# A coupled recurrence beside a mixture of experts: eight coupling matmuls of two widths in place of twelve

### What is the reference?

```python
def derivative(q, p, drive):
    i_couple = tanh(q) @ coupling.T
    dq = q - q**3 / 3 - p + drive + i_couple + bias
    dp = EPSILON * (q + ALPHA - BETA * p)
    return dq, dp
# each of 32 steps: four derivatives, each at a point that the one before gives
q = clip(q + DT / 6 * (dq1 + 2*dq2 + 2*dq3 + dq4), -20, 20)
# feed-forward on the trace of q, 1024 tokens of 256
shared = (silu(x @ ws_gate) * (x @ ws_up)) @ ws_down
combine = top 4 of softmax(x @ router_w), normalised
hmid = silu(einsum("th,ehi->eti", x, w_gate)) * einsum("th,ehi->eti", x, w_up)
out = x_in + shared + einsum("eti,te,eih->th", hmid, combine, w_down)
```

### What does the change do?

The high and the low tanh become neighbours in one buffer. The high coupling weights then multiply both in one matmul of 64 columns, whose result lies in two accumulators, and the low weights multiply the high tanh in a matmul of 32 columns: eight matmuls a stage. VectorE first adds the second accumulator to the other terms (base_less), then the first. The four stores of a chunk's output are issued one after each of the next transposes, not together. GpSimd's preparation is cut into two functions with the same order after the first step. The planner has other constants, and so gives another order of the feed-forward work; seven weight pieces are split wholly on VectorE where there were five. With TH_ON_VECTOR at 0 its branch is never taken.

```diff
-        th_hi = sb("th_hi", [P, NH, B], F16)
-        th_lo = sb("th_lo", [P, NH, B], F16)
+        th_both = sb("th_both", [P, NH, 2, B], F16)
+        th_hi, th_lo = th_both[:, :, 0, :], th_both[:, :, 1, :]
+        base_less = sb("base_less", [P, NH, B])
...
-        ps_coupled = ps_scan[:, 0:SW].rearrange("p (n b) -> p n b", n=NH)
+        ps_coupled = ps_scan[:, 0:2 * SW].rearrange("p (n two b) -> p n two b", n=NH, two=2)
...
-                        out.append((n + DOWN_AGE, 0.324, ready, ("down", f, g, i)))
+                        out.append((n + (TAIL_DOWN_AGE if tail[0] else DOWN_AGE), 0.324, ready, ("down", f, g, i)))
...
-                    clock["tensor"] = max(clock["tensor"], t + span + COUPLE_AT) + 0.31
+                    clock["tensor"] = max(clock["tensor"], t + span + COUPLE_AT) + 0.22
...
-        LENGTHS, LENGTH_BY_K = [1.834, 2.243, 2.163, 2.086], [0.221, -0.0, -0.069, -0.14]
-        ON_VECTOR = [21, 22, 51, 54, 59]
-        DOWN_LATER, SPLIT_LEAD, DOWN_AGE, LOW_AGE = 3.18, 1.224, -10.555, 0.977
-        PATIENCE = {"vector": -0.015, "scalar": 0.154, "tensor": 0.152}
-        SPARE, COUPLE_AT, SQUARE_AT = [0.168, -0.013, 0.155, 0.216], 0.647, 1.309
+        LENGTHS, LENGTH_BY_K = [1.942, 2.111, 2.12, 2.025], [0.228, 0.093, 0.014, -0.137]
+        ON_VECTOR = [0, 7, 9, 18, 23, 39, 52]
+        DOWN_LATER, SPLIT_LEAD, DOWN_AGE, LOW_AGE = 5.342, 1.421, -20.372, 0.768
+        PATIENCE = {"vector": -0.142, "scalar": 0.379, "tensor": 0.145}
+        SPARE, COUPLE_AT, SQUARE_AT = [0.004, -0.104, 0.071, 0.332], 0.642, 1.154
         TRACE = 0
+        TH_AT = 1.068
+        TAIL_DOWN_AGE, TH_ON_VECTOR = 10.0, 0
...
-            def send(c):
-                sp.wait_ge(res_ok, c + 1)
-                for s in range(SPC):
-                    sp.dma_start(outs[c, s], x_tok[s * B:(s + 1) * B, c, :]).then_inc(out_sent, 16)
+            def send(c, s):
+                if s == 0:
+                    sp.wait_ge(res_ok, c + 1)
+                sp.dma_start(outs[c, s], x_tok[s * B:(s + 1) * B, c, :]).then_inc(out_sent, 16)
...
+            rows = []
             for kind, n, g in SYNC:
                 if kind == "load":
                     load(n)
                 elif kind == "turn":
                     turn(n, g)
+                    if rows:
+                        send(*rows.pop(0))
                 else:
-                    send(n)
+                    rows += [(n, s) for s in range(SPC)]
+            for c, s in rows:
+                send(c, s)
...
+            def p_less(c, s):
+                pool.wait_ge(p_now_ok, c * SPC + s + 1)
+                tt(d_less_p[:, :, :], drive_now[:, :, s, :], p_now[:, :, :], sub).then_inc(dlp_ok, 1)
+
             def p_parts(c, s):
...
+                stt(out=base_less[:, :, :], in0=ps_coupled[:, :, 1, :], scalar=CQ[k] / WSCALE, in1=base[:, :, :],
+                    op0=ALU.mult, op1=ALU.add).then_inc(less_ok, 1)
+                dve.wait_ge(less_ok, n + 1)
                 if k < 3:
-                    stt(out=y[:, k, :, :], in0=ps_coupled, scalar=CQ[k] / WSCALE, in1=base[:, :, :],
+                    stt(out=y[:, k, :, :], in0=ps_coupled[:, :, 0, :], scalar=CQ[k] / WSCALE, in1=base_less[:, :, :],
                         op0=ALU.mult, op1=ALU.add).then_inc(y_ok, 1)
...
                 for m in range(NH):
                     to = slice(m * P, (m + 1) * P)
-                    acc = ps_scan[:, m * B:(m + 1) * B]
-                    mm(acc, coup_hi[:, 0, to], th_hi[:, 0, :], start=True, stop=False)
-                    mm(acc, coup_hi[:, 1, to], th_hi[:, 1, :], start=False, stop=False)
-                    mm(acc, coup_lo[:, 0, to], th_hi[:, 0, :], start=False, stop=False)
-                    mm(acc, coup_lo[:, 1, to], th_hi[:, 1, :], start=False, stop=False)
-                    pe.wait_ge(th_lo_ok, n + 1)
-                    mm(acc, coup_hi[:, 0, to], th_lo[:, 0, :], start=False, stop=False)
-                    last = mm(acc, coup_hi[:, 1, to], th_lo[:, 1, :], start=False, stop=True)
+                    for half in range(NH):
+                        mm(ps_coupled[:, m, 0, :], coup_lo[:, half, to], th_both[:, half, 0, :],
+                           start=(m == 0 and half == 0), stop=False, skip_group_check=True)
+                pe.wait_ge(th_lo_ok, n + 1)
+                for m in range(NH):
+                    to = slice(m * P, (m + 1) * P)
+                    for half in range(NH):
+                        last = mm(ps_coupled[:, m, :, :], coup_hi[:, half, to], th_both[:, half, :, :],
+                                  start=False, stop=(half == 1), skip_group_check=True)
                 last.then_inc(coupled, 1)
```

More of the change, by code:

```diff
@@ L156, in build @@
         ps_scan = pb("ps_scan", [P, GC])
-        ps_logit = ps_scan[:, SW:SW + E]
+        ps_logit = ps_scan[:, 2 * SW:2 * SW + E]
         ps_cube = pb("ps_cube", [P, GC])
@@ L172, in build @@
         w_hi_ok, w_lo_ok, w_hi_here = sem("w_hi_ok"), sem("w_lo_ok"), sem("w_hi_here")
-        y_ok, coupled = sem("y_ok"), sem("coupled")
+        y_ok, coupled, less_ok = sem("y_ok"), sem("coupled"), sem("less_ok")
         th_hi_ok, th_ok, th_lo_ok = sem("th_hi_ok"), sem("th_ok"), sem("th_lo_ok")
@@ L271, in end_of @@
                 return done.get(item, FAR)
-            issued, pipe = [], [4.0]
+            issued, pipe, tail = [], [4.0], [False]
             def landing(j):
@@ L415, in plan @@
                 scan = T < NC * STG
+                tail[:] = [not scan]
                 if 1 <= c <= NC and i == 0:
@@ L424, in plan @@
                 if scan:
-                    fill("vector", stage[EARLY], t + (0.40, 0.14, 0.14, 0.65)[k], t + SQUARE_AT, SPARE[0])
+                    fill("vector", stage[EARLY], t + (0.40, 0.14, 0.14, 0.65)[k], t + (TH_AT if T < TH_ON_VECTOR else SQUARE_AT), SPARE[0])
                     clock["vector"] = max(clock["vector"], t + SQUARE_AT) + 0.42
@@ L523, in _ @@
             tt = nc.gpsimd.tensor_tensor
+            def p_less(c, s):
+                pool.wait_ge(p_now_ok, c * SPC + s + 1)
+                tt(d_less_p[:, :, :], drive_now[:, :, s, :], p_now[:, :, :], sub).then_inc(dlp_ok, 1)
             def p_parts(c, s):
[L527 to L533, removed]
+                pool.wait_ge(p_by_ok, 4 * (c * SPC + s + 1))
+                tt(p_part[:, 0:3, :, :], drive_now[:, None, :, s, :].to_broadcast([P, 3, NH, B]), p_by[:, :, :, :],
+                   sub).then_inc(p_part_ok, 1)
             def sums(c, s, k):
@@ L538, in tanh_low @@
                 def tanh_low():
+                    if n < TH_ON_VECTOR:
+                        return
                     pool.wait_ge(th_ok, n + 1)
-                    tt(th_lo[:, :, :], th[:, :, :], th_hi[:, :, :], sub).then_inc(th_lo_ok, 1)
+                    tt(th_lo, th[:, :, :], th_hi, sub).then_inc(th_lo_ok, 1)
                 if k == 0:
@@ L546, in sums @@
                 tanh_low()
+                if done == 0 and k == 0:
+                    p_parts(0, 0)
                 if k == 0:
@@ L561, in sums @@
                         pool.wait_ge(drive_now_ok, c + 1)
+                        p_less(c + 1, 0)
                         p_parts(c + 1, 0)
                     else:
+                        p_less(c, s + 1)
                         p_parts(c, s + 1)
@@ L586, in _ @@
             pool.wait_ge(drive_ok, NH)
-            p_parts(0, 0)
+            p_less(0, 0)
             chunk(0)
@@ L623, in tanh @@
                     act.wait_ge(y_ok, n + 1)
-                nc.scalar.activation(th_hi[:, :, :], of, ACT.Tanh).then_inc(th_hi_ok, 1)
+                nc.scalar.activation(th_hi, of, ACT.Tanh).then_inc(th_hi_ok, 1)
                 nc.scalar.activation(th[:, :, :], of, ACT.Tanh).then_inc(th_ok, 1)
@@ L715, in _ @@
             dve.wait_ge(cond_mm, 1)
-            c0 = ps_coupled
+            c0 = ps_scan[:, 0:SW].rearrange("p (n b) -> p n b", n=NH)
             nc.vector.tensor_copy(q_new[:, :, SPC - 1, :], c0).then_inc(y_ok, 1)
@@ L734, in before_coupling @@
                 n, done = c * STG + 4 * s + k, c * SPC + s
+                if n < TH_ON_VECTOR:
+                    dve.wait_ge(th_ok, n + 1)
+                    tt(th_lo, th[:, :, :], th_hi, ALU.subtract).then_inc(th_lo_ok, 1)
                 dve.wait_ge(sq_ok, n + 1)
@@ L762, in after_coupling @@
                 dve.wait_ge(coupled, n + 1)
+                stt(out=base_less[:, :, :], in0=ps_coupled[:, :, 1, :], scalar=CQ[k] / WSCALE, in1=base[:, :, :],
+                    op0=ALU.mult, op1=ALU.add).then_inc(less_ok, 1)
+                dve.wait_ge(less_ok, n + 1)
                 if k < 3:
-                    stt(out=y[:, k, :, :], in0=ps_coupled, scalar=CQ[k] / WSCALE, in1=base[:, :, :],
+                    stt(out=y[:, k, :, :], in0=ps_coupled[:, :, 0, :], scalar=CQ[k] / WSCALE, in1=base_less[:, :, :],
                         op0=ALU.mult, op1=ALU.add).then_inc(y_ok, 1)
                     return
```

(2 more changed lines are left out.)

### Where does the old version spend its time?

One profiled execution on the slowest core, in us unless ns is written; L12 is line 12 of the kernel. 1 busy time (PEld: TensorE's weight loads), 2 busy tenths in 40 slices (PEclk: granted clock), 3 DMA queues, 4 the chain that ended last, 5 costly groups with the idle time before them and its releaser, 6 DMA issues.

```text
span 330.3 us, 8848 instructions
## 1 busy us (share of the span) xinstructions
PE 282.8 (86%) x2711; PEld 157.8 (48%) x2711; DVE 254.7 (77%) x1116; ACT 223.0 (68%) x1031; POOL 142.9 (43%) x364
## 2 busy tenths in 40 slices
PE   2335489949899899999999999999999998999992
PEld 1223244525455455556545655555555554554441
DVE  1787889998799777878887779777977796775541
ACT  5889989895757667776775767776776675752220
POOL 3565645463345455555544535454554453510000
PEclk9999999987999999999999999999999999999999
DMA  5999851722422461333143123611444233323532
GB/s 154 249 245 253 275 174 33 152 41 67 50 47 62 85 78 23 79 66 68 32 81 66 35 57 72 83 35 34 80 77 55 34 77 69 65 43 69 100 64 48
DMA packets 83347, 28.68 MB, mean 87 GB/s; under 512 B 76866, under 2 KB 82788, under 8 KB 83300
## 3 DMA queue, kind: packets, MB, share of 16 engines
q1 hardware_dynamic: 83300, 28.13, 42.4%
HBM read 12.39 MB, written 1.05 MB: 41 GB/s over the span
## 4 chain that ended last, share of the span: by engine, by line
PE 43%; DVE 23%; DMA 10%; ACT 9%; issue 7%; SPq 4%; POOL 2%; DVEq 0%; ACTq 0%; POOLq 0%
PE ps_gate L946 11%; PE ps_up L946 11%; PE ps_out L981 9%; DMA hidT<-hid 9%; DVE ps_up L849 6%; PE ps_out L983 5%; DVE hid L859 3%; SPq L493 2%; DVE y L764 2%; DVE ps_cube L736 2%; DMA stage_g<-in_L_ffn_w_gate_dram 1%; PE ps_scan L938 1%; POOL th_lo L540 1%; ACT wg_hi L664 1%; DVE base L756 1%
## 5 line engine op out<-in xcount | busy, mean ns | idle before, releaser
L981 PE MATMUL ps_out<-wd,hidT 128*128 128x512 f16 x224 | 79.6, 384 | 8.7 <-DMA hidT<-hid 7.9
L540 POOL TENSOR_TENSOR th_lo<-th,th_hi 128x64 f16<-128x64 f32 x128 | 43.5, 340 | 98.3 <-ACT th L625 97.7
L849 DVE SCALAR_TENSOR_TENSOR ps_up<-ps_up,comb,silu 128x96 f32<-128x96 f32 (+2 forms) x288 | 72.6, 305 | 8.8 <-PE ps_up L946 8.6
L983 PE MATMUL ps_out<-wd,hidT 128*128 128x256 f16 x224 | 61.7, 275 | 0.0
L624 ACT ACTIVATE th_hi<-y 128x64 f16<-128x64 f32 x96 | 24.6, 256 | 53.6 <-DVE y L764 52.3
L933 PE MATMUL ps_scan<-th_hi,coup_hi 128*128 128x32 f16 x256 | 44.1, 181 | 16.0 <-ACT th_hi L624 14.4
L938 PE MATMUL ps_scan<-th_lo,coup_hi 128*128 128x32 f16 x256 | 42.9, 181 | 13.2 <-POOL th_lo L540 12.7
L934 PE MATMUL ps_scan<-th_hi,coup_hi 128*128 128x32 f16 x256 | 43.2, 178 | 0.0
L935 PE MATMUL ps_scan<-th_hi,coup_lo 128*128 128x32 f16 x256 | 43.2, 178 | 0.0
L936 PE MATMUL ps_scan<-th_hi,coup_lo 128*128 128x32 f16 x256 | 43.2, 178 | 0.0
L946 PE MATMUL ps_gate<-wg_hi,tok_hi 128*128 128x512 f16 x112 | 43.1, 385 | 0.1
(11 more groups left out here) (106 smaller groups left out, 715.7 us busy)
## 6 DMA issues: line engine op xcount, KB each, us to landing
stage_g<-in_L_ffn_w_gate_dram SPq DMA_DIRECT2D x8, 384.0 KB, 6.2
stage_u<-in_L_ffn_w_up_dram SPq DMA_DIRECT2D x8, 384.0 KB, 6.5
stage_d<-in_L_ffn_w_down_dram SPq DMA_DIRECT2D x4, 768.0 KB, 6.4
out_dram<-x_tok SPq DMA_DIRECT2D x32, 32.0 KB, 1.8
x_tok<-in_x_dram SPq DMA_DIRECT2D x4, 224.0 KB, 6.2
hidT<-hid SPq DMA_TRANSPOSE x56, 3.1
stage_g<-in_L_ffn_ws_gate_dram SPq DMA_DIRECT2D x2, 256.0 KB, 5.5
stage_u<-in_L_ffn_ws_up_dram SPq DMA_DIRECT2D x2, 256.0 KB, 3.1
```

The costliest lines, as they stand in the source:

```text
L540: tt(th_lo[:, :, :], th[:, :, :], th_hi[:, :, :], sub).then_inc(th_lo_ok, 1)
L849: last = stt(out=up_bank(n)[:, a:b], in0=up_bank(n)[:, a:b], scalar=CSCALE if e is None else comb[:, f % 2, e:e + 1], in1=silu_slot(n)[:, ...
L981: mm(ps_out[:, :], hidT[:, g, i, :], wd[:, tile, :, :].rearrange("p a h -> p (a h)"), start=(g == 0 and i == 0), stop=False, skip_group_ch ...
L983: last = mm(ps_out[:, H:2 * H], hidT[:, g, GT + i, :], wd[:, tile, 0, :], start=False, stop=final, skip_group_check=True)
```

### What were the times without the change?

| what | before |
|---|---|
| median of three runs | 330.42 us |
| profiled execution's own time | 332.04 us |
| its span in the trace | 330.3 us |
| TensorE matmul busy | 282.8 us (86%) |
| VectorE busy | 254.7 us (77%) |
| ScalarE busy | 223.0 us (68%) |
| GpSimd busy | 142.9 us (43%) |
| chain that ended last, by engine | TensorE 43%, VectorE 23%, DMA 10%, ScalarE 9% |
| in that chain, transposes of the hidden values | 9% |

### What was predicted before the run?

The prediction took TensorE to bound the kernel from about 94 us on, VectorE close behind and busier between 30 and 94 us. Its sum was 330.4 + 6 - 4.3 - 3 - 3 = 326 us, range 319 to 334 us.

### Faster or slower?

New time over old: 1.0125, so slower.

The kernel after takes 334.68 us (334.1 to 335.67) against 330.27 us for the kernel before on the same chip: a ratio of 1.0125, 95% interval 1.0095 to 1.0155. It is slower by 1.25%, and the time lies above the predicted range.

The account below looks back on a forecast made before the run.

Parts of the forecast that it names:

- TensorE bounds the kernel from 94 us on: Where the change acts, TensorE bounds from about 94 us, VectorE close behind: 61.56 against 52.11 of 64 us busy.
- Eight matmuls take 0.21 us a stage instead of 0.30: Coupling on TensorE: eight matmuls, four twice as wide, take about 0.21 us; over 128 stages 11.5 us less work.
- A dependent operation holds VectorE 0.26 us: Before each y: one more dependent VectorE operation, 0.26 us by the starts of p_raw and p_now; 128 make 33 us.
- It still fits into VectorE's idle time after 94 us: After 94 us: 8.3 us more takes VectorE from 52.11 to about 60.4 of 64 us, which still fits.
- half of the 8.6 us of TensorE time saved there can be kept: In the 96 stages after 94 us: about half the TensorE saving stays, 4.3 us, as VectorE blocks the rest.
- 3 us more from earlier room: Matmuls removed from earlier stages give later feed-forward work 3 us more room.
- 6 us lost in the early part: Early part: 4 us charged between 30 and 94 us, where VectorE is full, and 2 us for the first dozen stages.
- 2 of them in the first three steps: First dozen stages, bound by the recurrence: each 0.26 - 0.09 = 0.17 us longer, 2 us in all.
- 3 us from the single stores: Sending outputs singly shortens the wait of transposes behind stores, perhaps 3 us.
- the 4.3 not kept: After 94 us: about half of the 8.6 us TensorE saving is lost, as VectorE stands in the way.
- The rival that the prediction itself named: VectorE full through the whole scan, each of 128 stages 0.05 us longer, ending at 336 us; slower had 0.30.

### Why was the prediction wrong?

Main cause: the added addition on VectorE. Without it, and so without the product of the high weights with the low tanh in its result, the changed kernel takes 320.3 us, a ratio of 0.966 to the kernel before; with it 1.0125. So it costs 0.0465 of 330.4 us, 15.4 us. Against that stand 6.3 us for the four saved matmuls (with the twelve matmuls put back and no added operation the changed kernel has a ratio of 0.985, with the eight 0.966) and 4.9 us for the new order of work with the single stores (0.985 against 1). So 15.4 - 6.3 - 4.9 = 4.2 us, about the 1.25% measured; as the terms are differences of the same ratios, that they add up is no test of them.

It costs by VectorE's time far more than by its place in the recurrence: with an equal operation put behind y, where the next stage's point is already out, the kernel took 334.6 us, 1.010 times the kernel before. The Trainium skill, "TensorE: Matmul & The Clock Gate", in the table at its head, calls VectorE's queue a strict FIFO; this run is in line with that, as what stood behind the operation paid for it with 14.3 us.

- TensorE bounds the kernel from 94 us on: right for the kernel before. With the twelve matmuls put back into the changed kernel TensorE was 67% of the chain that ended last. The sum kept that bound also with one more operation in each stage; then VectorE was 40% of the chain and TensorE 31%.
- Eight matmuls take 0.21 us a stage instead of 0.30: right, the timeline has 0.22. The Trainium skill, "TensorE: Matmul & The Clock Gate", section "Wait — 56ns, not 53.3ns?", says that matmuls never start less than about 25 ns apart, however few columns they have, and follow the columns above that; the traces agree, with 25 ns for 32 columns and 30 ns for 64.
- A dependent operation holds VectorE 0.26 us: right, 0.25 measured.
- It still fits into VectorE's idle time after 94 us, so that half of the 8.6 us of TensorE time saved there can be kept, with 3 us more from earlier room: this is the step that failed. VectorE's 52.11 busy us of 64 looked like 12 us of room for 8.3. Between the clips that end steps 8 and 32, the changed kernel took 201.4 us without the operation and 210.6 with it, 9.2 us for it; with twelve matmuls and the old order it had been 209.4. All that the matmuls and the order gave there was spent, and 1.3 us more. By busy time there was room: without the operation VectorE was idle 26.7 of the 192 us from 94 to 286 us, and the 88 added operations of that stretch take 22 us (88 x 0.25). But only 18.2 us of the idle time were waits for other engines, and the operation took up 9.4 of them; 8.8 stayed, 5.6 of them ahead of one router operation that waits for ScalarE. So the idle time in this fixed order was waiting for particular results, and not room for any work. That the order matters is shown also by the cost of the same operation, 20.6 us in the old order and 15.4 in the new; a plan made anew around the operation was not run.
- 6 us lost in the early part, 2 of them in the first three steps: near the mark for the operation alone, which costs 5.2 us by the end of step 8 (84.05 against 78.90). Over the kernel before 3.2 us are left, 1.9 of them in the first three steps (their last clip starts at 33.86 us against 31.95). That 1.9 met the 2 is luck: without the operation that clip starts at 31.91 us, so the operation costs 0.16 us in each of these stages and not 0.26, and the saved matmuls give next to nothing and not 0.09.
- 3 us from the single stores: not separated from the new order; together they gave 4.9 us. TensorE's waits for transposed hidden values fell from 7.9 us to 1.6 with the twelve matmuls put back into the changed kernel, so that part of the forecast has support, but the stores by themselves were not tried.

By size: 14.6 us of gains were booked and 11.2 came. The matmuls gave 6.3 of the 11.6 booked for them (8.6 + 3), and the order, which the prediction put at nothing, gave 4.9 together with the stores' 3. For the operation 10.3 us were booked (4 + 2 + the 4.3 not kept) and 15.4 were taken. The rival that the prediction itself named, VectorE full through the scan at 336 us, came nearest: VectorE was busy 173.11 of the 192 us from 94 to 286 us, and the recurrence ended 4.4 us later (294.67 against 290.24), 0.035 us a stage where the rival had 0.05. The work behind it was 2.1 us shorter.

In the old order the same arithmetic cost far more, 347.8 us against 332.5, of which the operation made 20.6. Why the new order bears the operation better, 15.4 against 20.6 us, stays open. The traces place the difference: up to the end of step 8 the operation costs 5.5 us in the old order (86.40 against 80.90) and 5.2 in the new, and from there to step 32 14.2 (219.56 against 205.40) and 9.2.

### What carries over to other kernels?

Work moved from the busiest engine to the second busiest is priced by running the kernel once without it: here 128 operations of 0.25 us, 32 us of an engine that was idle 18% of the time from 94 to 286 us in the kernel before (157.32 of 192 us busy), cost 15 us. By these runs idle time is not to be counted as room unless the engine's next piece of work, in its fixed order, can use it. A change to the arithmetic that comes with a new schedule is to be read as two, for here they had opposite signs: -4.9 us for the schedule, and +9.1 for the arithmetic in it.

### What did the runs show of the hardware that was not expected?

VectorE's busy time undercounts such an operation. The kernel after has 21.0 us more of it than the same kernel without the operation (276.2 against 255.2), 0.16 us for each of 128, though the starts of the work lie 0.25 us further apart: each operation overlaps the end of the one ahead of it, and the 0.04 us between the end of base_less (206.73) and y (206.77) counts as idle.

About half of the 0.25 us is the wait for the operation's end. In the kernel with the operation behind y, it starts 0.13 us after y, for which it does not wait (204.19 and 204.32), and the next work, which waits for its end, 0.25 us later (204.57). No run had the operation without that wait.

TensorE's granted clock fell to half, its 1.2 GHz level, between 70 and 82 us in the kernel after (it was 0.50 from 74 to 78 us in the kernel before too):

```profile
70.00:74.00 4.00, 0.95 (x15) 0.64 (x16) 3.69 (x18) 3.10 (x17) 2.08 (x5) 0.79 0.47 91
74.00:78.00 4.00, 2.77 (x18) 1.26 (x17) 3.93 (x13) 2.96 (x12) 2.09 (x4) 0.50 0.51 177
78.00:82.00 4.00, 2.83 (x14) 1.28 (x15) 3.89 (x18) 3.15 (x15) 1.29 (x4) 0.50 0.08 16
```

In the stretch in which it fell the engine was busy 0.95 of 4 us, and VectorE 3.69. It is no cause of the result: between 62 and 94 us the mean clock is 0.89 before, 0.84 after, and 0.79 in the kernel without the operation, which is the fastest of the three.
